# V into the block-diagonal buffer by DMA, from one compact copy

## The diff under test

V leaves PSUM in one copy of 128 partitions into a new buffer v_sb, in which each head's 32 columns are followed by a column of ones, set once at the start. Four DMAs from SyncE then put the four groups of 32 partitions into v_bd, whose index of the diagonal block is now the outermost free one, so that each row of a DMA is one run of 4 x 3 x 33 elements (1584 bytes) on both sides. The columns of ones travel with V, and VectorE no longer sets them in v_bd. The matmul reads v_bd in four runs of 33 columns, and the sums stand at the end of each block of ps_o. In SyncE's order the four DMAs of chunk s-2 stand between the load of chunk s+1 and the store of chunk s-4, and its steps are no longer a loop.

```diff
-        v_bd = sb("v_bd", [P, 2, NB, H, PPB * D + PPB])
+        v_sb = sb("v_sb", [P, 2, NB, H, D + 1])
+        v_bd = sb("v_bd", [P, 2, PPB, NB, H, D + 1])
...
-        ps_o = ps_ok[0:C, :, 0:PPB * D + PPB]
+        ps_o = ps_ok[0:C, :, 0:PPB * (D + 1)].rearrange("c b (j e) -> c b j e", e=D + 1)
...
+            def spread_v(st, d):
+                par = (st.s + d) % 2
+                sp.wait_ge(v_copied, st.n(d))
+                if st.after(d - 2):
+                    sp.wait_ge(pv_done, st.n(d - 2))
+                for j in range(PPB):
+                    rows = slice(j * PAIR, (j + 1) * PAIR)
+                    sp.dma_start(v_bd[rows, par, j, :, :, :].rearrange("k b h e -> k (b h e)"),
+                                 v_sb[rows, par, :, :, :].rearrange("k b h e -> k (b h e)")).then_inc(v_spread[par], 16)
...
-            for c in range(2, X_SLOTS + 1):
+            for c in range(2, X_SLOTS):
                 load(Step(c), 0)
-            with sp.Fori(1, CHUNKS // X_SLOTS - 1) as it:
-                cache = {}
-                for u in range(X_SLOTS):
-                    st = Step(u, sp, it, cache)
+            sp.wait_ge(act_zeroed, 4)
+            sp.wait_ge(dve_consts, 6)
+            for s in range(2, STEPS):
+                st = Step(s)
+                if X_SLOTS <= s + 1 < CHUNKS:
                     load(st, 1)
+                if st.has(-2):
+                    spread_v(st, -2)
+                if st.has(-X_SLOTS):
                     store(st, -X_SLOTS)
...
                     if st.after(-4):
-                        act.wait_ge(pv_done, st.n(-4))
-                    for j in range(PPB):
-                        rows = slice(j * PAIR, (j + 1) * PAIR)
-                        last = nc.scalar.copy(v_bd[rows, par, :, :, j * D:(j + 1) * D], v_ps[rows])
-                    last.then_inc(v_ready, 1)
+                        act.wait_ge(v_spread[par], st.uses(-4, 2, PPB))
+                    nc.scalar.copy(v_sb[:, par, :, :, 0:D], v_ps).then_inc(v_copied, 1)
...
+            nc.vector.memset(v_sb[:, :, :, :, D:D + 1].rearrange("p s b h e -> p (s b h) e"), 1.0).then_inc(dve_consts, 1)
...
-            def sum_columns():
-
-                dve.wait_ge(act_zeroed, 4)
-                for j in range(PPB):
-                    last = nc.vector.memset(v_bd[j * PAIR:(j + 1) * PAIR, :, :, :, PPB * D + j:PPB * D + j + 1]
-                                            .rearrange("p s b h n -> p (s b h) n"), 1.0)
-                last.then_inc(dve_consts, 1)
...
-                        nc.vector.reciprocal(o_rcp[:, b0:b1, :], ps_o[:, b0:b1, PPB * D:]).then_inc(o_rcp_ready, 1)
+                        nc.vector.reciprocal(o_rcp[:, b0:b1, :], ps_o[:, b0:b1, :, D]).then_inc(o_rcp_ready, 1)
...
-                    pe.wait_ge(v_ready, st.n(-3))
+                    pe.wait_ge(v_spread[par], st.uses(-3, 2, PPB))
...
-                                last = nc.tensor.matmul(ps_o[h * D:(h + 1) * D, b, :], exp_t[:, par, b, h, :], v_bd[:, par, b, h, :],
+                                last = nc.tensor.matmul(ps_o[h * D:(h + 1) * D, b, :, :], exp_t[:, par, b, h, :], v_bd[:, par, :, b, h, :],
                                                         start=True, stop=True, tile_position=(0, h * D))
...
                     if st.after(-2):
-                        pe.wait_ge(v_ready, st.n(-2))
+                        pe.wait_ge(v_copied, st.n(-2))
```

More of the change, by code:

```diff
@@ L159, in build_preact_window_attention @@
         k2_ready = sem("k2_ready")
-        v_ready = sem("v_ready")
+        v_copied = sem("v_copied")
+        v_spread = [sem(f"v_spread{i}") for i in range(2)]
         s_done = sem("s_done")
@@ L214, in n_rstd, with uses @@
                 return self.value(X_SLOTS * RSTD_STEPS, (self.s + d) * RSTD_STEPS + k)
-            def uses(self, d, slots):
-                return self.value(16 * X_SLOTS // slots, 16 * ((self.s + d) // slots + 1))
+            def uses(self, d, slots, parts=1):
+                return self.value(16 * parts * X_SLOTS // slots, 16 * parts * ((self.s + d) // slots + 1))
             def chunk(self, d):
@@ L364, in zero_slot @@
                                zero_t[0:C, :].broadcast_to([C, PAIRS * H * PAIR])).then_inc(act_zeroed, 1)
-                nc.scalar.copy(v_bd[:, par, :, :, :].rearrange("p b h n -> p (b h n)"),
-                               zero_t[:, :].broadcast_to([P, NB * H * (PPB * D + PPB)])).then_inc(act_zeroed, 1)
+                nc.scalar.copy(v_bd[:, par, :, :, :, :].rearrange("p j b h e -> p (j b h e)"),
+                               zero_t[:, :].broadcast_to([P, PPB * NB * H * (D + 1)])).then_inc(act_zeroed, 1)
             act.wait_ge(dve_consts, 1)
@@ L550, in normalise @@
                         dve.wait_ge(o_rcp_ready, st.n(-3, part))
-                        nc.vector.tensor_tensor(o_n[:, b0:b1, :, :], ps_o[:, b0:b1, 0:PPB * D].rearrange("c b (j d) -> c b j d", j=PPB),
+                        nc.vector.tensor_tensor(o_n[:, b0:b1, :, :], ps_o[:, b0:b1, :, 0:D],
                                                 o_rcp[:, b0:b1, :].unsqueeze(3).broadcast_to([C, b1 - b0, PPB, D]),
@@ L586, in step @@
                         spread_bias(0)
-                        sum_columns()
                     if st.at(2):
@@ L692, in exp_v @@
                     par = (st.s - 3) % 2
-                    if st.at(3):
-                        pe.wait_ge(dve_consts, 6)
                     if st.at(STEPS - 2):
                         keep_warm(2)
-                    pe.wait_ge(v_ready, st.n(-3))
+                    pe.wait_ge(v_spread[par], st.uses(-3, 2, PPB))
                     if st.after(-4):
```

## The program it belongs to

```python
x = x + attention(group_norm(x))          # x: (32, 16, 16, 96), float32; 32 groups of 3 channels
# attention, on windows of 16 tokens, 3 heads of 32 channels:
qkv = x @ Wqkv + bqkv
q, k, v = jnp.split(qkv, 3, axis=-1)
attn = jnp.einsum('bgihd,bgjhd->bghij', q * SCALE, k)
attn = jax.nn.softmax(attn + bias[None, None], axis=-1)
out = jnp.einsum('bghij,bgjhd->bgihd', attn, v).reshape(B, G, P, D)
return out @ Wm + bm
```

## Baseline

| what | value |
|---|---|
| median of 3 timed runs | 113.14 us (113.03 to 114.87) |
| profiled execution | 113.2 us, span 111.5 us |
| TensorE matmul busy | 98.2 us (88% of the span) |
| VectorE busy | 96.1 us (86%) |
| ScalarE busy | 97.9 us (88%) |
| GpSimd busy | 37.5 us (34%) |
| granted TensorE clock | 1.0 throughout |
| V copies, L405 | 64 of 466 ns, 29.9 us |
| x loads, issue to landing | 192 KB each, 2.6 us |
| output stores, issue to landing | 192 KB each, 2.2 us |

### Its profile

How to read it: one execution, slowest core, us unless ns; L and a number is a source line. 1 busy time by engine, 2 the same in 40 slices (tenths; PEclk the granted TensorE clock), 3 DMA queues, 4 the chain that set the end, 5 groups by cost and what they waited for, 6 DMA issues and landing times.

```text
span 111.5 us, 4023 instructions
## 1 busy us (share of the span) xinstructions
PE 98.2 (88%) x1434; PEld 78.1 (70%) x1434; DVE 96.1 (86%) x276; ACT 97.9 (88%) x199; POOL 37.5 (34%) x111
## 2 busy tenths in 40 slices
PE   2998795898999999999999999999999998997880
PEld 2875544777777877878787777777787776775670
DVE  5852899699999999999999999999999999688960
ACT  7994799999999999999999999999999999999200
POOL 6742717060515142433324151506070705100000
PEclk9999999999999999999999999999999999999999
DMA  2630000203222132314050505050413102200034
GB/s 75 165 96 0 0 6 0 71 3 79 74 71 76 47 100 58 83 22 119 5 137 0 141 0 141 0 136 5 112 29 90 51 0 71 53 23 0 18 88 115
DMA packets 17191, 6.57 MB, mean 59 GB/s; under 512 B 17084, under 2 KB 17181, under 8 KB 17181
## 3 DMA queue, kind: packets, MB, share of 16 engines
q1 hardware_dynamic: 17180, 6.44, 21.9%
HBM read 3.30 MB, written 3.15 MB: 58 GB/s over the span
## 4 chain that ended last, share of the span: by engine, by line
ACT 65%; issue 17%; PE 6%; POOL 3%; DMA 2%; DVE 2%; ACTq 1%; POOLq 0%; DVEq 0%
ACT v_bd L405 23%; ACT xn_t L394 15%; ACT k_bd L423 8%; ACT expd L412 7%; ACT q_t L424 6%; ACT k_bd L383 5%; DMA x_in<-in_x_dram 2%; ACT k_bd L421 2%; PE ps_q L616 2%; POOL rstd L341 1%; PE ps_y L652 1%; PE ps_y L720 1%; POOL mean_sq L332 1%; PE ps_x L652 1%; PE ps_x L638 1%
## 5 line engine op out<-in xcount | busy, mean ns | idle before, releaser
L405 ACT COPY v_bd<-ps_v 32x384 f32<-32x384 f32 x64 | 29.9, 466 | 0.6
L736 PEld LDWEIGHTS ps_v<-w_qkv_sb,xn_t 128*128 128x128 f32 x128 | 16.7, 191 | 7.8 <-ACT v_bd L405 5.1
L332 POOL TENSOR_TENSOR mean_sq<-group_stats 96x2 f32<-96x2 f32 x16 | 4.5, 284 | 45.6 <-DVE group_stats L544 45.6
L672 PE MATMUL ps_s<-k_bd,q_t 128*32 128x96 f32 x496 | 13.6, 248 | 6.2 <-ACT k_bd L383 5.4
L731 PE MATMUL ps_q<-xn_t,w_qkv_sb 128*128 128x512 f32 x32 | 18.0, 644 | 0.0
L705 PE MATMUL ps_ok<-v_bd,exp_t 128*32 128x132 f32 x384 | 17.6, 278 | 0.4 <-DVE exp_t L563 0.4
L652 PE MATMUL ps_y<-w_m_sb,o_t 128*128 128x96 f32 x120 | 17.0, 284 | 0.5 <-DVE o_t L572 0.4
L652 PEld LDWEIGHTS ps_y<-w_m_sb,o_t 128*128 128x128 f32 x120 | 14.5, 191 | 4.0 <-DVE o_t L572 3.8
L687 PE MATMUL ps_ok<-xn_t,w_qkv_sb 128*32 128x512 f32 x32 | 16.7, 604 | 0.5 <-ACT xn_t L394 0.4
L394 ACT ACTIVATE xn_t<-ps_x,shift,rstd 96x256 f32<-96x256 f32 x32 | 16.2, 556 | 0.9 <-POOL shift L343 0.5
L736 PE MATMUL ps_v<-w_qkv_sb,xn_t 128*128 128x128 f32 x128 | 16.9, 275 | 0.0
(11 more groups left out here) (60 smaller groups left out, 146.6 us busy)
## 6 DMA issues: line engine op xcount, KB each, us to landing
x_in<-in_x_dram SPq DMA_DIRECT2D x16, 192.0 KB, 2.6
out_dram<-y_out SPq DMA_DIRECT2D x16, 192.0 KB, 2.2
w_qkv_sb<-in_L_conv_Wqkv_dram SPq DMA_DIRECT2D x1, 108.0 KB
w_m_sb<-in_L_conv_Wm_dram SPq DMA_DIRECT2D x1, 36.0 KB
rel_sb<-in_L_conv_rel_table_dram SPq DMA_DIRECT2D x1, 0.6 KB
w_qkv_sb<-in_L_conv_bqkv_dram SPq DMA_DIRECT2D x1, 1.1 KB
w_m_sb<-in_L_conv_bm_dram SPq DMA_DIRECT2D x1, 0.4 KB
```

The source lines that it names most:

```text
L405: last = nc.scalar.copy(v_bd[rows, par, :, :, j * D:(j + 1) * D], v_ps[rows])
L672: last = nc.tensor.matmul(pair_s.rearrange("q h k -> q (h k)"), q_t[:, par, n, :], k_bd[:, par, n, :, :].rearrange("r h k -> r (h k)"), st ...
L736: last = nc.tensor.matmul(ps_v[:, b, :], xn_t[:, par, b * P:(b + 1) * P], w_qkv_sb[:, 2 * C - D:3 * C], start=True, stop=True)
```

## Timing with the edit

The kernel takes 116.31 us (116.08 to 117.34) after the change, 113.12 us before: a ratio of 1.03, 95% interval 1.0239 to 1.0362, so it is slower.

The account below looks back on a forecast made before the run. The prediction took VectorE (5.56 of 5.82 us a step), with TensorE close, to bound the kernel once ScalarE was relieved. It summed 113.1 - 0.6 - 1.0 + 0.5 to about 112.0 us and predicted 112.1 us, between 110.7 and 114.2.

Parts of the forecast that it names:

- ScalarE gives back 1.4 us a step: Steady steps: one 128-row V copy of 0.5 us replaces copies taking 1.90 us, so ScalarE gives back 1.4 us a step.
- Little of it reaches the step, since VectorE is as full: Steady steps: VectorE works 5.56 of 5.82 us; about 0.05 us a step gained, 0.6 us over 12 steps.
- 1 us from the fill and the last full step: Pipeline's fill, where VectorE waited once for scores, and the last full step: together another 1 us gained.
- The spreads are hidden in the full steps: Full steps: the four new DMAs land some 4 us after the copy; their product comes about 6 us after copies start.
- The strongest way to slower: SyncE's order: spreads hold the output store some 1.6 us, TensorE waits 0.3 us for x in 12 steps; about 115.6 us.
- slower by over 2%: Whole kernel: the outcome of running slower by over 2% after the change, given a chance of 0.13.
- The end gives back 0.5 us: Last product: copy, issues and landing want about 4.2 us where 3.1 us are there; 0.5 us or so lost.

## Looking back

### Why the prediction was wrong

The forecast was a small gain, 112.1 us (110.7 to 114.2); the kernel took 116.31. The step that failed is the one that took the four new DMAs (the spreads, which put V from its compact copy into the block-diagonal buffer) to be hidden in the full steps. The main cause is a ring of waits through SyncE, which had slack before the change (between 35 and 90 us GpSimd's copy waited for a store once, 0.5 us) and sets the step after it (nine waits, 28.5 us): store issued, store landed, GpSimd's copy into y_out, next x load, four spreads, next store. In the trace one turn is 5.98 us, of which the four spreads' issue is 2.46 us; without them it would be 3.5 us. The steps went from 5.80 us to 5.99 on average. With the store put ahead of the four spreads in the full steps, and nothing else changed, the step was 5.76 us and the kernel took 113.2 us; with four slots instead of two for y_out, the buffer that is stored, and the order unchanged, 113.5 us. So the ring accounts for 3.1 of the 4.2 us by which the forecast missed. Without the ring the change still gains nothing against the 113.2 us of the kernel before: fill and steps give 1.1 us, and the end takes 1.2 us back.

Point by point:

- *ScalarE gives back 1.4 us a step.* It did: the compact copy took 0.47 us, the four old ones 1.90.
- *Little of it reaches the step, since VectorE is as full: 0.05 us a step, and 1 us from the fill and the last full step.* Right in kind, and in the total nearly in size. With the spreads left out after the first two chunks (the products then read old values of V) the steps took 5.74 us on average against 5.80, and the first transpose of step 4 began 0.64 us sooner; the whole kernel took 111.7 to 112.0 us, 1.2 to 1.5 us less than before, where the forecast had 1.6 us ahead of the end's loss. With the spreads kept and the store first, 1.1 us of it was there.
- *The spreads are hidden in the full steps.* Their landing was hidden: no product waited for a spread before the last steps. Their issue was not. The forecast took 0.39 us for each, the time of an output store that stood apart; four in a row took 0.52 and three times 0.59 us, 2.46 us with the gaps, not 1.56. By 1.56 us the ring would be 3.5 + 1.6 = 5.1 us and harmless under a step of 5.76; by 2.46 us it is 6.0 us and sets the step. By this sum that one term decides; no run changed the issue time alone.
- *The strongest way to slower: the spreads hold the store, y_out is free later, the x load moves back, TensorE waits for x, 115.6 us.* This chain is what happened, and slower by over 2% had been given a chance of 0.13. The forecast named it but did not add up one turn of it; the sum, even with the short issue time, would have shown only some 0.7 us of slack. That its 115.6 us lies near the 116.31 is in part luck: it let TensorE wait 0.3 us for x in each of 12 steps and added that to the time in full. Measured between 35 and 90 us were nine waits of 0.87 us on average, while a step grew by 0.2 us.
- *The end gives back 0.5 us.* It gave back 1.2 us. The sum looked at the last chunk's product alone; its own figures, 4.2 us wanted where 3.1 us were there, made that product 1.1 us late (its wait was 1.23 us), and 0.5 us was entered without a reason. The product of the chunk before it waits for its own spread too (1.01 us), and the last scores stand behind it on TensorE. With the store first and the last chunk's V written by ScalarE straight from PSUM, 0.41 us of the end came back, near the 0.5; with the last two chunks so written, 0.81 us, and the kernel took 112.2 us. The other 0.4 us against the kernel before is a gap on VectorE ahead of the last addition (0.44 us, before the change 0.04), in which it waits for nothing that the profile shows; its cause is open.

The Trainium skill ("Perfetto Trace Analysis", section "DMA Instruction — HWDGE (DVE, Sync)") states that the bar of such a DMA on the issuing engine lasts from its waits' end until the sequencer is free again, and that the data's movement is not in it. The trace agrees: bars of 0.59 us, landings 2.0 us after the issue. Both numbers count in a ring, the bars for every DMA that stands ahead in the queue's order, the landing for the one that is waited for.

### What to carry to other kernels

Before a DMA is put into a queue that also loads and stores, find the rings that run through that queue (store, landing, buffer free, next load) and add up one turn with the new issues in it; compare it with the step, and put the new DMAs behind those that the ring needs. When an engine is relieved, ask first how full the next one is: here 1.4 us a step taken off ScalarE was worth 0.06 us, because VectorE had 5.5 us of recorded work in a step of 5.76. At the end of a pipeline there is less other work to hide a DMA's landing: before the change the last product with V started 3.1 us after its copies, in a full step some 6 us, and the landing showed for the last two chunks, not only for the last.

### What the runs showed that was not expected

The issue time of a DMA on SyncE was longer right behind a spread. The output store took 0.58 us right behind the four spreads (changed kernel, and the one with four slots for y_out), and 0.39 us when SyncE had had a pause before it (kernel before, and the one with the store first). The first of the four spreads took 0.52 us right behind a load and 0.51 us after a pause, the others mostly 0.59 us, each behind a spread. The traces show the times, not the reason.

A second point: 3.2 MB of further transfers hardly changed the landing of the others (2.6 us for the loads before and after, 2.2 and 2.3 us for the stores).
